# An attention and feed-forward block: its opening's transfers, bias, norm rows and group order rearranged

### What is the reference?

```python
def reference(x, wq, bq, wu, bu, gamma, beta, fc1_q, fc1_scales, fc1_bias, fc2_q, fc2_scales, fc2_bias):
    xn = layernorm(x)                                   # x: [2, 2048, 256]
    # attention: the projected rows serve as query, key and value at once
    q = einsum('bse,oe->bso', xn, wq) + bq
    qh = q.reshape(16, b, s, 16)                        # a block of 128 rows becomes a head of 2048 places of 16
    attn = softmax(einsum('hbqd,hbkd->hbqk', qh, qh) / sqrt(256))
    s = einsum('hbqk,hbkd->hbqd', attn, qh).reshape(b, s, 256) @ wu.T + bu
    # feed-forward on a second norm of xn
    h = layernorm_of(xn) * gamma + beta
    y = silu(h @ dequant(fc1_q, fc1_scales) + fc1_bias)
    z = y @ dequant(fc2_q, fc2_scales) + fc2_bias
    return x + s * silu(xn + 0.5 * z)
```

### What was edited?

- x and its transposed form are laid out in DRAM so that a partition's data are one long row. Group 0's x goes first, then all of wq in one transfer, then the three other groups of x in one transfer. The other groups' columns of x are issued when wq has landed; the bias rows, the columns of constants and the three weight matrices are issued when all of x has landed.
- The bias of the first group comes as one row of 256 numbers and is spread over the partitions by a TensorE multiplication with ones, into PSUM. TensorE multiplies the column sums of wq ahead of group 0's rows.
- The first group's centring writes from PSUM to SBUF and reorders there. The scaled rows then read SBUF, and the bias from PSUM.
- The second norm's steps for later groups start behind the first group's chain: 9 steps ahead of the chunks and 20 behind the unit ("keys", 1). Before it was 2 inside the first group's chain, 7 ahead of the chunks, and the rest behind that unit.
- The rows of both norms (hn, xn) are written by VectorE, not GpSimd: hn behind the normalised q_rows, xn one group for each of the first fc1 units.
- Both halves of the first group's queries are copied by ScalarE. Seven idle multiplications of TensorE are put between the third and the fourth half of scores.

```diff
-WARM = (9, 18)
-REST_STEPS = (2, 7)
+WARM = (8, 7, 18)
+REST_STEPS = (9, 20)
...
-        bq_bc = attn_T[:, :, :].rearrange("p h n -> p (h n)")
+        minus_w_sum_by_place = attn_T[:, :, :].rearrange("p h n -> p (h n)")
+        bq_bc = acc_T[:, EMB:2 * EMB]
...
-            sp.dma_start(x_in[:, 0, :], x_rows[0]).then_inc(x_loaded[0], 16)
-            sp.dma_start(wq_sb[:, 0, :], wq_t[:, 0, :]).then_inc(wq_loaded[0], 16)
-            for g in range(1, GROUPS):
-                sp.dma_start(x_in[:, g, :], x_rows[g]).then_inc(x_loaded[g], 16)
+            sp.dma_start(x_in[:, 0, :], x_rows[:, 0, :]).then_inc(x_loaded[0], 16)
+            sp.dma_start(wq_sb[:, :, :], wq_t).then_inc(wq_loaded, 16)
+            sp.dma_start(x_in[:, 1:GROUPS, :], x_rows[:, 1:GROUPS, :]).then_inc(x_loaded[1], 16)
+            sp.wait_ge(x_loaded[1], 16)
+            sp.dma_start(bq_bc, bq_rows).then_inc(bq_rows_loaded, 16)
...
-            def normalise_rows(dst, first, done):
-
-                for g in range(GROUPS):
-                    pool.tensor_scalar(dst[:, g, :], x_in[:, g, :], ln_mv[:, g, 0:1], ln_rstd[:, first + g:first + g + 1],
-                                       ALU.subtract, ALU.mult).then_inc(done, 1)
-
-            pool.wait_ge(ln_step[1], 2 * LATER + 2 + 2 + 3 * NEWTON)
-            normalise_rows(hn, GROUPS, hn_ready)
...
-            normalise_rows(xn, 0, xn_ready)
...
-            act.dma_start(xT[:, :, rows_of(0)], x_cols[:, :, rows_of(0)].rearrange("h p n -> p h n")).then_inc(x0_cols_loaded, 16)
-            act.dma_start(wq_sb[:, 1, :], wq_t[:, 1, :]).then_inc(wq_loaded[1], 16)
-            act.dma_start(xT[:, :, P:ROWS], x_cols[:, :, P:ROWS].rearrange("h p n -> p h n")).then_inc(x_cols_loaded, 16)
-            act.dma_start(bq_bc, bq_rows).then_inc(bq_loaded, 16)
+            act.dma_start(xT[:, 0, :, :].rearrange("p h n -> p (h n)"), x_cols[:, 0, :]).then_inc(x0_cols_loaded, 16)
+            act.dma_start(bq_sb[:, :], bq_row).then_inc(bq_loaded, 16)
             act.wait_ge(ones_ready, 1)
             act.activation(warm_exp[:, :], ones[:, 0:1], ACT.Exp)
+            act.wait_ge(wq_loaded, 16)
+            act.dma_start(xT[:, 1:GROUPS, :, :].rearrange("p g h n -> p g (h n)"), x_cols[:, 1:GROUPS, :]).then_inc(x_cols_loaded, 16)
...
+            act.activation(minus_w_sum_by_place.rearrange("p (c h d) -> p c h d", h=EH, d=HD),
+                           w_sum_ps.rearrange("p (h d c) -> p c h d", h=EH, d=HD), ACT.Copy).then_inc(w_sum_by_place, 1)
...
-            act.wait_ge(query_bank_turned, 1)
-            act.activation(queries[:, 0, 0:4, :].rearrange("p c n -> p (c n)"), query_bank[0], ACT.Copy)\
-                .then_inc(queries0_ready[0], 1)
+            for i in range(2):
+                act.wait_ge(query_bank_turned, i + 1)
+                act.activation(queries[:, 0, i * 4:(i + 1) * 4, :].rearrange("p c n -> p (c n)"), query_bank[i], ACT.Copy)\
+                    .then_inc(queries0_ready, 1)
...
-                dve.wait_ge(w_sum_saved, 1)
-                dve.scalar_tensor_tensor(out=raw_ps[0], in0=minus_w_sum, scalar=ln_mv[:, 0, 0:1], in1=raw_ps[0],
+                dve.wait_ge(w_sum_by_place, 1)
+                dve.scalar_tensor_tensor(out=q_rows[:, 0, :].rearrange(flat_by_place, h=EH, d=HD),
+                                         in0=minus_w_sum_by_place.rearrange(flat_by_place, h=EH, d=HD), scalar=ln_mv[:, 0, 0:1],
+                                         in1=raw_ps[0].rearrange(by_place, h=EH, d=HD),
...
-            def scaled(out, layout):
-                return dve.scalar_tensor_tensor(out=out, in0=raw_ps[0].rearrange(layout, h=EH, d=HD),
-                                                scalar=ln_rstd[:, 0:1], in1=bq_bc.rearrange(layout, h=EH, d=HD),
+            def scaled(out):
+                return dve.scalar_tensor_tensor(out=out.rearrange(rows_by_place, h=EH),
+                                                in0=q_rows[:, 0, :].rearrange(flat_by_place, h=EH, d=HD),
+                                                scalar=ln_rstd[:, 0:1], in1=bq_ps.rearrange(by_place, h=EH, d=HD),
...
-                for g in range(1, GROUPS):
-                    dve.wait_ge(x_loaded[g], 16)
-                    dve.bn_stats(stats[:, g, :], x_in[:, g, :]).then_inc(step, 1)
-                    yield
-                for g in range(1, GROUPS):
-                    dve.wait_ge(step, g)
-                    dve.bn_aggr(ln_mv[:, g, :], stats[:, g, :]).then_inc(step, 1)
-                    yield
-                dve.wait_ge(step, 2 * LATER)
+                dve.wait_ge(x_loaded[1], 16)
+                dve.bn_stats(stats[:, 3, :], x_in[:, 3, :]).then_inc(step, 1)
+                yield
+                dve.wait_ge(step, 1)
+                dve.bn_aggr(ln_mv[:, 3, :], stats[:, 3, :]).then_inc(step, 1)
+                yield
+                dve.wait_ge(step, 2)
+                dve.wait_ge(w_sum_saved, 1)
                 dve.wait_ge(raw_in_psum, GROUPS)
                 centre(3, raw_ps[3])
                 yield
+                for g in range(1, 3):
+                    dve.bn_stats(stats[:, g, :], x_in[:, g, :]).then_inc(step, 1)
+                    yield
+                for g in range(1, 3):
+                    dve.wait_ge(step, 2 + g)
+                    dve.bn_aggr(ln_mv[:, g, :], stats[:, g, :]).then_inc(step, 1)
+                    yield
                 dve.wait_ge(raw_saved, 1)
                 for g in range(1, 3):
+                    dve.wait_ge(step, 4 + g)
...
+                dve.wait_ge(bq_rows_loaded, 16)
...
+                yield from normalise_rows(hn, GROUPS, hn_ready)
+                yield from normalise_rows(xn, 0, xn_ready)
+
+            def normalise_rows(dst, first, done):
+                for g in range(GROUPS):
+                    dve.tensor_scalar(dst[:, g, :], x_in[:, g, :], ln_mv[:, g, 0:1], ln_rstd[:, first + g:first + g + 1],
+                                      ALU.subtract, ALU.mult).then_inc(done, 1)
...
-            for _ in range(REST_STEPS[0]):
-                next(rest)
...
-            dve.wait_ge(bq_loaded, 16)
-            scaled(q0_hi[:, :, :].rearrange(rows_by_place, h=EH), by_place).then_inc(q0_hi_ready, 1)
-            scaled(values[:, 0, :, 0:HD].rearrange(rows_by_place, h=EH), by_place).then_inc(values_ready, 1)
+            dve.wait_ge(bq_in_psum, 1)
+            scaled(q0_hi[:, :, :]).then_inc(q0_hi_ready, 1)
+            scaled(values[:, 0, :, 0:HD]).then_inc(values_ready, 1)
...
-            dve.wait_ge(query_bank_turned, 2)
-            dve.tensor_copy(queries[:, 0, 4:8, :].rearrange("p c n -> p (c n)"), query_bank[1]).then_inc(queries0_ready[1], 1)
             dve.tensor_copy(spread_keys(1, REST_KEYS), row_part(1, REST_KEYS)).then_inc(key_lo_spread[1], 1)
-            for _ in range(REST_STEPS[1]):
+            for _ in range(REST_STEPS[0]):
...
-                    for _ in rest:
-                        pass
+                    for _ in range(REST_STEPS[1]):
+                        next(rest)
                     halve_scales()
+                if unit in FC1_UNITS:
+                    next(rest, None)
...
-                    mm = pe.matmul(raw_ps[g], xT[:, k, rows_of(g)], wq_sb[:, k, :], start=(k == 0), stop=(k == EH - 1))
+                    mm = pe.matmul(raw_ps[g], xT[:, g, k, :], wq_sb[:, k, :], start=(k == 0), stop=(k == EH - 1))
...
-            pe.wait_ge(x0_cols_loaded, 16)
-            raw(0)
+            pe.wait_ge(wq_loaded, 16)
             for k in range(EH):
                 mm = pe.matmul(w_sum_ps, minus_ones, wq_sb[:, k, :], start=(k == 0), stop=(k == EH - 1))
             mm.then_inc(w_sum_in_psum, 1)
+            pe.wait_ge(x0_cols_loaded, 16)
+            raw(0)
+            pe.wait_ge(bq_loaded, 16)
+            pe.matmul(bq_ps, ones[0:1, :], bq_sb[:, :], start=True, stop=True).then_inc(bq_in_psum, 1)
...
+                        if n == SCORE_SLOTS - 1 and not again:
+                            pe.wait_ge(raw_saved, 1)
+                            keep_warm(acc_ps[0], WARM[1])
```

More of the change, by code:

```diff
@@ L102, in build_program @@
     n_columns = 5 * EH + FC + FC * EH + EH * FC
-    x_rows = dram("x_rows", [GROUPS, P, EMB])
-    x_cols = dram("x_cols", [EH, P, ROWS])
+    x_rows = dram("x_rows", [P, GROUPS, EMB])
+    x_cols = dram("x_cols", [P, GROUPS, EH * P])
     wq_t = dram("wq_t", [P, EH, EMB])
@@ L109, in build_program @@
     columns = dram("columns", [P, n_columns])
+    bq_row = dram("bq_row", [1, EMB])
     bq_rows = dram("bq_rows", [P, EMB])
@@ L137, in build_program @@
         x_in = sb("x_in", [P, GROUPS, EMB])
-        xT = sb("xT", [P, EH, ROWS])
+        xT = sb("xT", [P, GROUPS, EH, P])
         xn = sb("xn", [P, GROUPS, EMB])
@@ L149, in build_program @@
         cols = sb("cols", [P, n_columns])
+        bq_sb = sb("bq_sb", [1, EMB])
         q_hi = sb("q_hi", [P, LATER, EH, P], F32R)
@@ L216, in build_program @@
         bank = [scores_ps[:, i * QT:(i + 1) * QT] for i in range(2 * SCORE_SLOTS)]
```

(31 more changed lines are left out.)

### Where does the old version spend its time?

The page is one execution under the profiler, slowest core; times in us unless marked ns, Lnnn a source line. Parts: engine busy times, 40 slices in busy tenths (PEclk is TensorE's granted clock), DMA queues, the critical chain, the costliest instruction groups (busy, mean ns, idle before and its releaser), DMA issues.

```text
span 177.2 us, 3259 instructions; the slowest of 8 cores (174.8 to 177.2 us)
## 1 busy us (share of the span) xinstructions
PE 157.0 (89%) x989; PEld 61.6 (35%) x989; DVE 77.1 (44%) x171; ACT 142.4 (80%) x147; POOL 48.5 (27%) x61
## 2 busy tenths in 40 slices
PE   6766798599899889999999899999998998888790
PEld 6544242143222223423333234333332333222290
DVE  0557556127533474444444943224677144400042
ACT  2116789479899799999999999899999999999500
POOL 4016007999700404404444004000100002870000
PEclk9999799789999999999999999999999999999999
DMA  5896000005999999996000000000000000011001
GB/s 123 196 308 233 6 4 0 0 2 86 110 124 114 110 124 117 113 124 59 0 0 4 2 0 0 0 4 0 2 0 4 0 0 0 4 59 31 4 7 37
DMA packets 10150, 9.34 MB, mean 53 GB/s; under 512 B 1168, under 2 KB 9744, under 8 KB 9872
## 3 DMA queue, kind: packets, MB, share of 16 engines
q1 hardware_dynamic: 9296, 8.29, 33.4%
q10 hardware_dynamic: 832, 0.79, 1.9%
HBM read 3.83 MB, written 0.52 MB: 25 GB/s over the span
## 4 chain that ended last, share of the span: by engine, by line
PE 58%; issue 9%; DMA 9%; ACT 8%; SPq 6%; DVE 4%; POOL 2%; ACTq 1%; DVEq 0%; POOLq 0%
PE accs L1156 24%; PE scores L1116 16%; ACT ring L545 8%; PE accs L1108 6%; DMA attn_T<-bq_rows 5%; PE accs L1098 4%; DMA queries<-q_lo 4%; SPq L364 3%; SPq L359 3%; POOL hn L438 2%; PE scores L994 2%; PE accs L1172 2%; PE accs L1085 1%; PE accs L1004 1%; DVE queries L711 0%
## 5 line engine op out<-in xcount | busy, mean ns | idle before, releaser
L545 ACT ACTIVATE ring<-scores,shift 128x1024 f32<-128x1024 f32 x128 | 133.7, 1126 | 12.9 <-PE scores L1116 12.2
L1156 PE MATMUL accs<-ring,values 128*32 128x512 f32 x512 | 69.7, 616 | 6.0 <-ACT ring L545 6.0
L1116 PE MATMUL scores<-queries,keys 64*128 64x512 f32 x256 | 47.8, 452 | 2.1 <-DMA queries<-q_lo 1.0
L1116 PEld LDWEIGHTS scores<-queries,keys 64*128 64x128 f32 x256 | 20.1, 188 | 56.0 <-issue 56.0
L1156 PEld LDWEIGHTS accs<-ring,values 128*32 128x32 f32 x512 | 10.5, 108 | 28.0 <-issue 27.6
L792 DVE SCALAR_TENSOR_TENSOR u<-accs,s_quarter,u 128x512 f32<-128x512 f32 x14 | 10.5, 751 | 19.1 <-PE accs L1108 19.1
L462 POOL TENSOR_SCALAR y_hi<-y_sb 128x512 fp32r<-128x512 f32 x8 | 4.9, 618 | 44.8 <-DVE y_sb L781 44.8
L469 POOL TENSOR_SCALAR q_sq<-q_sq 128x512 f32<-128x512 f32 x2 | 1.2, 617 | 39.1 <-ACT q_sq L537 39.1
L772 DVE SCALAR_TENSOR_TENSOR y_pre<-accs,cols,y_pre 128x512 f32<-128x512 f32 x8 | 6.0, 751 | 11.8 <-PE accs L1098 11.8
L768 DVE TENSOR_SCALAR y_pre<-accs,cols 128x512 f32<-128x512 f32 x8 | 6.5, 810 | 10.3 <-PE accs L1098 10.3
L464 POOL TENSOR_TENSOR y_lo<-y_sb,y_hi 128x512 fp32r<-128x512 f32 x8 | 10.3, 1286 | 1.2
(11 more groups left out here) (114 smaller groups left out, 122.9 us busy)
## 6 DMA issues: line engine op xcount, KB each, us to landing
w_int<-fc_q SPq DMA_DIRECT2D x2, 1024.0 KB, 12.5
keys<-q_hi SPq DMA_DIRECT2D x12, 128.0 KB, 6.7
keys<-q_lo SPq DMA_DIRECT2D x12, 128.0 KB, 8.4
queries<-q_hi SPq DMA_DIRECT2D x12, 64.0 KB, 6.8
queries<-q_lo SPq DMA_DIRECT2D x12, 64.0 KB, 8.5
x_in<-x_rows SPq DMA_DIRECT2D x4, 128.0 KB, 5.6
out_cols<-res SPq DMA_DIRECT2D x4, 128.0 KB, 1.8
xT<-x_cols ACTq DMA_DIRECT2D x1, 384.0 KB, 7.8
```

The lines of the kernel that those rows point to most:

```text
L545: act.activation(ring[:, n % RING, :], score_ps[n % SCORE_SLOTS], ACT.Exp, bias=0.0 if again else shift[:, g:g + 1], scale=SCALE).then_inc ...
L1116: mm = pe.matmul(target[:, b * QT:(b + 1) * QT], keys[half, g, c, :], queries[half, g, 4 * h:4 * h + 4, :].rearrange("p c n -> p (c n)"), ...
L1156: mm = pe.matmul(acc_ps[g % 2][q * VW:(q + 1) * VW, :], values[:, g, c, :], ring[:, (2 * t + q // 2) % RING, q % 2 * QT:(q % 2 + 1) * QT], ...
```

### How long did it take before?

| What | Value |
| --- | --- |
| Time, median of 3 runs | 178.08 us (177.68 to 178.86) |
| Time of the profiled execution | 178.78 us |
| Its span, slowest core (all cores) | 177.2 us (174.8 to 177.2 us) |
| Busy: TensorE, ScalarE, VectorE, GpSimd | 157.0, 142.4, 77.1, 48.5 us |
| Chain that ended last: TensorE, issue, DMA, ScalarE | 58%, 9%, 9%, 8% |
| ScalarE's exponentials | 133.7 us busy, 12.9 us idle before them |
| First scores of the second group | start at 58.45 us, after 1.04 us of waiting for a DMA |
| First product of group 0 on TensorE (needs wq, group 0's columns) | starts at 5.41 us |
| Other groups' columns of x, issue to landing | 7.8 us |
| Busy in 58.2 to 151.6 us: TensorE, ScalarE | 91.25 and 88.49 of 93.40 us |

### Faster or slower?

The kernel now needs 1.3% less time.

The changed kernel takes 175.43 us (median of nine runs, 174.55 to 176.96) against 177.93 us of the kernel before, timed beside it. The ratio is 0.9866, with a 95% interval of 0.9829 to 0.9902: 2.5 us faster, where 6.1 us were forecast (178.1 to 172.0 us). The time lies just inside the stated range, whose upper end was 175.6 us.

The account below looks back on a forecast made before the run. Up to 39 us the kernel was taken to be bound by a chain feeding ScalarE's exponentials. Three terms, 2.7, 1.3 and about 2.3 us, summed to 6.3 us, for a forecast of 172.0 us, range 170.2 to 175.6 us.

Parts of the forecast that it names:

- First term: Opening: bias through TensorE and earlier columns let the first exponential start at about 13.8 us instead of 16.47 us: 2.7 us.
- Second term: First six exponentials: ScalarE's copy of the second queries and the idle multiplications take about 1.3 us of the gap.
- Third term: Wait of turn_h for hn: VectorE writes the rows, hn ready about 1.5 us sooner; about 2.3 us of the gap goes.
- way to a slower kernel: Opening: columns take 7.8 us, stop TensorE until 13 us, VectorE's 20 steps delay the third keys: 180 us; slower 0.05.
- gains there reach the end: Behind the opening: unit order is fixed and TensorE or ScalarE nearly full, so the opening's gains should reach the end whole.

### Why was the prediction wrong in size, and where the 2.5 us came from?

The direction was right and the sum was not: 6.3 us in three terms (172.0 us as the forecast), 2.5 us measured (175.4 us, ratio 0.9866, 0.9829 to 0.9902). That 175.4 us still lies inside the stated range, by 0.2 us, is owed to the range and not to the sum.

**Main cause of the outcome.** The kernel became faster because the first exponential starts earlier, as the median of the cores at 14.0 us and not at 15.8 us. In the kernel before, TensorE was done with the other groups' products on seven of eight cores and waited 0.42 to 1.38 us for VectorE's key rows of the first group; VectorE had waited for the bias rows on four cores and for another group's x on the other four. In the changed kernel VectorE waits for neither, and the products start 1.04 us earlier (9.91 to 8.87 us), since the other groups' columns land earlier. With the opening's part of the change alone (transfers, bias, centring, copies of the queries, later place of the second norm) the kernel ran at 0.981 (0.977 to 0.985) of the time before, so it carries all the gain. With that part but the transfers as they were, it ran at 0.997 (0.994 to 1.001): without the new transfers there is no gain clear of zero. In that run the columns came 0.8 us later than in the kernel before, and the clock was lowered on four of eight cores; the new transfers without the rest of the opening were not tried, and order, size and layout of the transfers were not parted. So how the gain is shared between transfers and VectorE's chain stays open. The kernel became no faster than that because the wait at turn_h (the unit in which TensorE transposes the rows hn), the largest single stop of the exponentials, stayed as it was.

**First term, an earlier first exponential: 2.7 us forecast, 1.84 us measured** (15.84 to 14.00 us as medians). Nearly every step of it came as forecast: the scaling (8.5 us as the median, 8.7 us forecast), the columns (8.9 us, near 9 us forecast), the first exponential (14.0 us, 13.8 us forecast). What was wrong is the start: 16.47 us is the slowest core of one execution, and the median core of that execution stood at 15.84 us. Read on the slowest core of each execution the gain is the same, 1.87 us, but there it is the end that was off: 14.60 us, since the columns came at 9.47 us. The forecast also took the bias rows for the only thing that held the first group's rows back, which was so on four cores of eight. The first exponential is now bound by the columns: it came 5.1 to 5.2 us after TensorE's first product of the other groups on all cores, since these products (2.83 us) still stand ahead of the first transposes.

**Second term, the gaps among the first six exponentials: 1.3 us forecast, about 0.7 us measured**, from the first exponential to the first of q_rows, the later groups' normalised rows (10.55 to 9.82 us between the medians of these marks). The forecast read a clock of 0.79 there on the slowest core. On the five cores whose clock fell, that stretch took 10.80 to 11.08 us, so 1.0 to 1.3 us went, as forecast; on the other three (0, 3 and 7) of the same execution it took 9.35 to 9.54 us, with no such loss to win back. The idle multiplications were not what won it: left out, the kernel ran at 0.988 (0.984 to 0.992), the median core's span the same within 0.15 us, and the clock still held on seven of eight cores, where the stretch was 0.35 to 0.76 us shorter than with them. Which other part of the change holds the clock there was not tried by itself.

**Third term, VectorE's rows: 2.3 us forecast, nothing measured.** This is the step that failed. The forecast took hn ready 1.5 us sooner as turn_h 1.5 us sooner. But turn_h also waits until VectorE has copied the third keys out of PSUM. While GpSimd wrote the rows, VectorE made that copy beside it; now VectorE writes the four rows first (2.79 us) and the copy (0.68 us) follows, and it is the copy that ends TensorE's wait. From the first q_rows to turn_h it took 5.41 us before the change and 5.41 us after it. With the rows put back on GpSimd it took 5.3 us, and the kernel ran at 0.986 (0.981 to 0.992), as the whole change did. The prediction did name this delay of the third keys, as its way to a slower kernel, but put nothing for it into the sum. The rows themselves were also mis-sized: 0.70 to 0.83 us each beside GpSimd's copies, not 0.5 us, so hn was whole 4.41 us after the first q_rows against 5.16 us before, on the slowest cores: 0.75 us sooner, not 1.5 us.

The medians of the first and the second term, 1.84 and 0.73 us, and 0.0 us for the third make 2.6 us by the time of turn_h (31.80 to 29.22 us), and the timed kernels differ by 2.5 us. That the two agree so well is partly luck, since the median spans of these two executions differ by 4.25 us. Part of the rest lies behind the opening: the second group's first scores, which waited 0.65 to 1.23 us for their transfers on every core before, waited on one core of eight after. The forecast put nothing for that wait.

**That gains there reach the end was right.** In the kernel before, it is 140.4 to 141.3 us from the end of the stop at turn_h to the end of the span on all eight cores, though that stop ended as early as 33.83 us and as late as 36.47 us. With turn_q (the unit from which the later groups' transfers start) put ahead of turn_h, so that TensorE has work while VectorE writes hn, the exponentials' stop of 2.4 to 3.8 us shrank to 0.57 us and the kernel ran at 0.974 (0.969 to 0.978) of the time before. What the forecast had hoped for in the third term was there to be won, by order and not by a faster engine. Not tried: the other groups' products behind the first group's transposes.

### What carries over to other kernels?

A unit that waits for two things comes no sooner when one of them is made faster and put ahead of the other on the other's engine; list all that a wait needs, and on which engine each stands in line. Before a gap of the slowest core is counted as a gain, read the same mark on all cores: two of the three terms were too large in part since the one core shown was a bad case. And where an order in a program can move the wait behind work that is ready, try it before moving work between engines.

### What did the runs show of the hardware?

VectorE's normalised row (128 x 256, SBUF to SBUF) took 0.41 us for xn, with GpSimd idle, and 0.70 to 0.83 us for hn, when GpSimd copied and squared other rows at the same time:

```profile
L681 DVE TENSOR_SCALAR hn<-x_in,ln_mv,ln_rstd x4: 700/749/828, 26.1 to 28.1; 128x256 f32<-128x256 f32 x4
```

```profile
46.83 0.41 DVE L681 TENSOR_SCALAR xn<-x_in,ln_mv,ln_rstd 128x256 f32<-128x256 f32 x1
```

Both rows are of the slowest core of after; the first gives shortest, median and longest in ns. The Trainium skill, on the page "SBUF — State Buffer", section "SBUF: two separate sides", has VectorE, in certain of its modes, and GpSimd share a pair of ports that one of them holds for a whole instruction while the other waits. The 1.7 to 2.0 times longer rows agree with it; in which mode VectorE ran them no run shows.

The same wait of TensorE did not always cost its clock. At turn_h it waited about 2.4 us on all cores of the changed kernel; on cores 3 and 6 the granted clock fell (0.56 in the 3.8 us that followed on core 3), and the exponentials stood still for 3.8 us, while on the other six the stop was 2.35 to 2.38 us. With the rows on GpSimd the same wait was 2.3 us, and the mean granted clock from 26 to 40 us was 0.88 on all eight cores, with stops of 2.80 to 3.81 us; without the idle multiplications the wait was 2.4 to 2.8 us, and the clock was 0.88 there on seven cores. What decides between the two, no run shows.
